# Differential attention without a reciprocal of the softmax sums, and a narrower transpose of its result

### What does this kernel compute?

```python
# x: (16, 1024, 256), 16 heads, each with two softmaxes over head dimension 8, values of 16
probs = softmax(q @ k.T)                      # (b, 32, s, s)
probs = probs.reshape(b, 16, 2, s, s)
w = probs[:, :, 0] - lam * probs[:, :, 1]
attn = w @ v                                  # (b, 16, s, 16)
rms = rsqrt(mean(attn * attn, axis=-1) + EPS) # EPS = 1e-5
attn = attn * rms * subln_g * (1 - LAMBDA_INIT)
# then @ Wo, a layer norm and a residual, and an expert layer with routing
```

### What does the change do?

The two halves are multiplied crosswise: the first half by the softmax sum of the second, the second half by the scaled sum of the first, so the result is larger than before by the product of both sums. The epsilon under the root is multiplied with the square of that product. The result holds two query blocks of 16 values side by side in 32 columns, where it held one block and 16 zero columns, and its transpose has 256 columns instead of 512. The store writes 32 partitions of each quarter in one transfer, in an order that puts the two blocks where they belong.

```diff
--- before.py
+++ after.py
@@ -485,12 +485,12 @@
             zeros, negated, rest = sb("zeros", [P, BLK]), sb("negated", [P, BLK]), sb("rest", [P, BLK])
             parts = sb("parts", [P, PARTS, BLK], BF16)
             sums_t = sb("sums_t", [P, 2, BLOCKS, BLK])
-            inverse = sb("inverse", [P, 2, BLOCKS])
-            normed, attn_t = sb("normed", [P, 2, BLOCKS, VD]), sb("attn_t", [P, BLOCKS, BLK])
+            scaled_s1, both = sb("scaled_s1", [P, BLOCKS]), sb("both", [P, BLOCKS])
+            normed, attn_t = sb("normed", [P, 2, BLOCKS, VD]), sb("attn_t", [P, BLOCKS // 2, 2, VD])
             attn, square = sb("attn", [P, BLOCKS, VD]), sb("square", [P, BLOCKS, VD])
             mean_eps, rms = sb("mean_eps", [P, BLOCKS]), sb("rms", [P, BLOCKS])
             sixteen_eps, minus_half = sb("sixteen_eps", [P, BLOCKS]), sb("minus_half", [P, BLOCKS])
-            out = sb("out", [P, 2, HALF])
+            out = sb("out", [P, 2, HALF // 2])
             lam_in, lam_prod = sb("lam_in", [P, 4, HD]), sb("lam_prod", [P, 2, HD])
             lam_dot, lam_exp, neg_lam = sb("lam_dot", [P, 2]), sb("lam_exp", [P, 2]), sb("neg_lam", [P, 1])
             ps_e = ctx.enter_context(nc.psum_tensor("at_ps_e", [P, SLOTS, HALF], F32))
@@ -506,11 +506,10 @@
                                                            sem("sums_read"))
             tries_done, max_done, max_turned, split_done = (sem("tries_done"), sem("max_done"), sem("max_turned"),
                                                             sem("split_done"))
-            max_stored, inverse_done, attn_done, out_done = (sem("max_stored"), sem("inverse_done"), sem("attn_done"),
-                                                             sem("out_done"))
+            max_stored, attn_done, out_done = sem("max_stored"), sem("attn_done"), sem("out_done")
             out_stored, pool_step = [sem("out_stored0"), sem("out_stored1")], sem("pool_step")
-            ONES = 5
-            SPLIT_STEPS, FINISH_STEPS = 4, 10
+            ONES = 4
+            SPLIT_STEPS, FINISH_STEPS = 4, 14
             block = ctx.enter_context(nc.Block())
 
             @block.sync
@@ -541,8 +540,9 @@
                     sp.wait_ge(out_done, n + 1)
                     for g in range(QUAD):
                         rows = self.attn_scr[bass.ds(2 * VD * n + VD * (g // 2), VD)]
-                        sp.dma_start(rows[:, (g % 2) * HALF:(g % 2 + 1) * HALF],
-                                     out[32 * g:32 * g + VD, u % 2]).then_inc(out_stored[u % 2], 16)
+                        columns = rows[:, (g % 2) * HALF:(g % 2 + 1) * HALF]
+                        sp.dma_start(columns.rearrange("v (s c) -> s v c", s=2),
+                                     out[32 * g:32 * g + 32, u % 2]).then_inc(out_stored[u % 2], 16)
 
                 def turn(n, u, load, rows):
                     if rows:
@@ -570,7 +570,6 @@
             @block.gpsimd
             def _(pool):
                 nc.gpsimd.memset(v[:, :, :, VD * TILES:], 1.0).then_inc(ones_set, 1)
-                nc.gpsimd.memset(attn_t[:], 0.0).then_inc(ones_set, 1)
                 nc.gpsimd.memset(zeros[:], 0.0).then_inc(ones_set, 1)
                 nc.gpsimd.memset(sixteen_eps[:], VD * EPS).then_inc(ones_set, 1)
                 nc.gpsimd.memset(minus_half[:], -0.5).then_inc(ones_set, 1)
@@ -593,18 +592,26 @@
                 def finish(n, base):
 
 
-                    pool.wait_ge(inverse_done, n + 1)
-                    nc.gpsimd.tensor_tensor(inverse[:, 1], inverse[:, 1], neg_lam[:].to_broadcast([P, BLOCKS]),
+                    s1, s2 = sums_t[:, 0, :, VD], sums_t[:, 1, :, VD]
+                    pool.wait_ge(sums_read, 2 * n + 2 + 1)
+                    nc.gpsimd.tensor_tensor(scaled_s1[:], s1, neg_lam[:].to_broadcast([P, BLOCKS]), ALU.mult).then_inc(
+                        pool_step, 1)
+                    nc.gpsimd.tensor_tensor(both[:], s1, s2, ALU.mult).then_inc(pool_step, 1)
+                    nc.gpsimd.tensor_tensor(normed[:, 0], sums_t[:, 0, :, 0:VD], s2.unsqueeze(2).to_broadcast([P, BLOCKS, VD]),
                                             ALU.mult).then_inc(pool_step, 1)
                     pool.wait_ge(pool_step, base + 1)
-                    nc.gpsimd.tensor_tensor(normed[:], sums_t[:, :, :, 0:VD],
-                                            inverse[:].unsqueeze(3).to_broadcast([P, 2, BLOCKS, VD]),
+                    nc.gpsimd.tensor_tensor(normed[:, 1], sums_t[:, 1, :, 0:VD],
+                                            scaled_s1[:].unsqueeze(2).to_broadcast([P, BLOCKS, VD]),
                                             ALU.mult).then_inc(pool_step, 1)
                     pool.wait_ge(pool_step, base + 2)
+                    nc.gpsimd.tensor_tensor(both[:], both[:], both[:], ALU.mult).then_inc(pool_step, 1)
+                    pool.wait_ge(pool_step, base + 4)
                     nc.gpsimd.tensor_tensor(attn[:], normed[:, 0], normed[:, 1], ALU.add).then_inc(pool_step, 1)
-                    pool.wait_ge(pool_step, base + 3)
+                    pool.wait_ge(pool_step, base + 5)
+                    nc.gpsimd.tensor_tensor(both[:], both[:], sixteen_eps[:], ALU.mult).then_inc(pool_step, 1)
+                    pool.wait_ge(pool_step, base + 6)
                     nc.gpsimd.tensor_tensor(square[:], attn[:], attn[:], ALU.mult).then_inc(pool_step, 1)
-                    step = 4
+                    step = 8
                     width = VD // 2
                     while width:
                         pool.wait_ge(pool_step, base + step)
@@ -612,11 +619,14 @@
                                                 ALU.add).then_inc(pool_step, 1)
                         step, width = step + 1, width // 2
                     pool.wait_ge(pool_step, base + step)
-                    nc.gpsimd.tensor_tensor(mean_eps[:], square[:, :, 0], sixteen_eps[:], ALU.add).then_inc(pool_step, 1)
+                    nc.gpsimd.tensor_tensor(mean_eps[:], square[:, :, 0], both[:], ALU.add).then_inc(pool_step, 1)
                     pool.wait_ge(pool_step, base + step + 1)
                     nc.gpsimd.tensor_tensor(rms[:], mean_eps[:], minus_half[:], ALU.pow).then_inc(pool_step, 1)
                     pool.wait_ge(pool_step, base + step + 2)
-                    nc.gpsimd.tensor_tensor(attn_t[:, :, 0:VD], attn[:], rms[:].unsqueeze(2).to_broadcast([P, BLOCKS, VD]),
+                    nc.gpsimd.tensor_tensor(attn_t[:].rearrange("p b s v -> p s b v"),
+                                            attn[:].rearrange("p (s b) v -> p s b v", s=2),
+                                            rms[:].rearrange("p (s b) -> p s b", s=2).unsqueeze(3).to_broadcast(
+                                                [P, 2, BLOCKS // 2, VD]),
                                             ALU.mult).then_inc(attn_done, 1)
 
                 def turn(n, rows, base):
@@ -677,14 +687,10 @@
                     dve.wait_ge(sums_done, GROUPS * n + TILES * (c + 1) + E_GROUPS)
                     nc.vector.transpose(sums_t[:, c].rearrange("p b d -> p (b d)"), ps_o[:]).then_inc(sums_read, 1)
 
-                def invert(n):
-                    dve.wait_ge(sums_read, 2 * n + 2 + 1)
-                    nc.vector.reciprocal(inverse[:], sums_t[:, :, :, VD]).then_inc(inverse_done, 1)
-
                 def turn_out(n, u):
                     dve.wait_ge(attn_done, n + 1)
                     dve.wait_ge(out_stored[u % 2], 16 * QUAD * ((n + 2 - u % 2) // 2))
-                    nc.vector.transpose(out[:, u % 2], attn_t[:].rearrange("p b d -> p (b d)")).then_inc(out_done, 1)
+                    nc.vector.transpose(out[:, u % 2], attn_t[:].rearrange("p b s v -> p (b s v)")).then_inc(out_done, 1)
 
                 def period(n, u, g, tries, rows=True, last_quad=True, this_quad=True):
                     if tries:
@@ -695,8 +701,6 @@
                         turn_maxima(n + 1, u + 1, 0)
                     if g == LAG - 1 and last_quad:
                         turn_sums(n - 1, 1)
-                    if g == LAG and last_quad:
-                        invert(n - 1)
                     if g == HEAD - 1 and last_quad:
                         turn_out(n - 1, u - 1)
                     if g == TILES + LAG - 1 and this_quad:
```

### What does the profiler show before the change?

How to read it: one execution, slowest core, us unless ns; L and a number is a source line. 1 busy time by engine, 2 the same in 40 slices (tenths; PEclk the granted TensorE clock), 3 DMA queues, 4 the chain that set the end, 5 groups by cost and what they waited for, 6 DMA issues and landing times. The chain is left out here.

```text
span 6380.1 us, 136852 instructions
## 1 busy us (share of the span) xinstructions
PE 5795.0 (91%) x36560; PEld 1822.4 (29%) x36560; DVE 5873.7 (92%) x6456; ACT 4714.8 (74%) x8950; POOL 1943.1 (30%) x3270
## 2 busy tenths in 40 slices
PE   7776999999999999999999999999999999996766
PEld 4442222222222222222222222222222222224424
DVE  7998999999999999999999999999999999976716
ACT  4553888888888888888888888888888888883313
POOL 6774222222222222222222222222222222225506
PEclk8887999999999999999999999999999999998877
DMA  4554122222222222222222222222222222205598
GB/s 141 153 153 137 38 49 49 49 49 49 49 49 49 49 49 49 49 49 49 49 49 49 49 49 49 49 49 49 49 49 49 49 49 49 49 18 185 194 322 280
DMA packets 435693, 491.11 MB, mean 77 GB/s; under 512 B 106451, under 2 KB 288883, under 8 KB 435171
## 3 DMA queue, kind: packets, MB, share of 16 engines
q1 hardware_dynamic: 434147, 483.60, 32.0%
q10 hardware_dynamic: 1024, 0.53, 0.0%
HBM read 360.60 MB, written 123.21 MB: 76 GB/s over the span
## 5 line engine op out<-in xcount | busy, mean ns | idle before, releaser
L652 ACT ACTIVATE at_e<-at_ps_e 128x512 f32<-128x512 f32 x8192 | 4232.9, 602 | 873.8 <-PE at_ps_e L750 873.7
L666 DVE TENSOR_REDUCE at_largest<-at_ps_m 128x1 f32<-128x1024 f32 x4096 | 4776.2, 1211 | 88.0 <-PE at_ps_m L777 28.5
L777 PE MATMUL at_ps_m<-k_stack,q_stack 48*128 48x512 bf16 x8192 | 2718.6, 386 | 171.5 <-DVE at_largest L666 125.9
L750 PE MATMUL at_ps_e<-q_stack,k_stack 51*128 51x512 bf16 x8192 | 2471.2, 382 | 72.7 <-ACT at_e L652 41.9
L765 PE MATMUL at_ps_o<-at_e,at_v 128*32 128x512 f32 x16384 | 2246.5, 620 | 1.2 <-issue 1.2
L750 PEld LDWEIGHTS at_ps_e<-q_stack,k_stack 51*128 51x128 bf16 x8192 | 625.9, 94 | 2412.8 <-ACT at_e L652 2180.9
L582 POOL TENSOR_TENSOR at_negated<-at_zeros,at_largest_t 128x32 f32<-128x32 f32 x256 | 64.5, 252 | 3173.5 <-DVE at_largest_t L673 3173.5
L777 PEld LDWEIGHTS at_ps_m<-k_stack,q_stack 48*128 48x128 bf16 x8192 | 621.2, 93 | 953.3 <-DVE at_largest L666 915.1
L765 PEld LDWEIGHTS at_ps_o<-at_e,at_v 128*32 128x32 f32 x16384 | 450.3, 149 | 525.1 <-issue 331.9
L617 POOL TENSOR_TENSOR at_rms<-at_mean_eps,at_minus_half 128x16 f32<-128x16 f32 x128 | 372.6, 2911 | 10.0
L430 PE MATMUL pr_ps_q<-pr_xn_t,pr_w 128*128 128x512 f32 x512 | 236.3, 605 | 4.6 <-issue 4.0
(11 more groups left out here) (128 smaller groups left out, 3105.3 us busy)
## 6 DMA issues: line engine op xcount, KB each, us to landing
k_stack<-k_parts SPq DMA_DIRECT2D x1536, 64.0 KB
q_stack<-q_parts SPq DMA_DIRECT2D x256, 192.0 KB
q_stack<-q_parts SPq DMA_DIRECT2D x256, 128.0 KB
w_first<-in_w SPq DMA_DIRECT2D x32, 1024.0 KB, 11.7
ex_w_second<-in_w SPq DMA_DIRECT2D x32, 1024.0 KB, 12.7
q_parts<-pr_parts SPq DMA_DIRECT2D x96, 256.0 KB, 2.9
k_parts<-pr_parts SPq DMA_DIRECT2D x96, 256.0 KB, 2.9
pr_x_in<-in_x SPq DMA_DIRECT2D x16, 1024.0 KB, 6.3
```

What stands on the lines that cost most here:

```text
L652: nc.scalar.activation(e[:, j % E_BUFS], ps_e[:, (HALVES * u + j) % SLOTS], ACT.Exp, scale=SCALE).then_inc(exp_done, 1)
L666: nc.vector.reduce_max(largest[:, u % 2, j // SIDE, j % SIDE:j % SIDE + 1], ps_m[:, j % 2], AX.X).then_inc(max_done, 1)
L750: nc.tensor.matmul(ps_e[:, (HALVES * u + j) % SLOTS], k_stack[rows, u, pair, c, kt * P:(kt + 1) * P], q_stack[rows, u, pair, c, half * HAL ...
L777: last = nc.tensor.matmul(ps_m[:, j % 2, half * HALF:(half + 1) * HALF], q_stack[rows, u, pair, c, t * P:(t + 1) * P], k_stack[rows, u, pa ...
```

### How fast was the old version?

| | before |
|---|---|
| median of 3 runs | 6379.37 us (6378.02 to 6382.0) |
| profiled execution, its own time | 6382.48 us |
| its span | 6380.1 us |
| VectorE busy | 5873.7 us (92%) |
| TensorE matmuls busy | 5795.0 us (91%) |
| ScalarE busy | 4714.8 us (74%) |
| GpSimd busy | 1943.1 us (30%) |

### Did it help?

The edit hardly moved the run time (-0.49%).

The changed kernel takes 6348.47 us, the median of five runs (6341.92 to 6353.0), against 6379.37 us for five runs of the kernel before (6375.19 to 6384.17). The ratio is 0.9951, 95% interval 0.9936 to 0.9965: faster by 31 us, about half of the 59 us that were forecast.

A forecast was written before the change was run, and what follows sets the result against it. VectorE was taken to pace attention; 0.25 us for the reciprocal plus 0.27 for the transpose, 0.52 us a quad over 125 quads, gave 65 us or 6314 us. With about a tenth off: 6320 us, range 6302 to 6364 us.

The forecast's parts named there:

- half of the result's transpose: VectorE's queue in attention: 256 columns instead of 512 take about 0.43 us instead of 0.70, saving 0.27 us a quad.
- the term of the reciprocal: VectorE's queue in attention: the reciprocal held it 0.25 us, and its removal saves that much a quad.
- The tenth taken off for TensorE's say: Attention's long stretches: reductions 1.18 us apart in ten, 1.11 in two, so about a tenth off the 65 us.
- the longer chain on GpSimd stays off the path: GpSimd's normalisation: about 1.5 us more, starting about 2.5 us earlier, with 3.1 us of room before the result's transpose.
- the stores run beside the work: Result stores: they move the same bytes in shorter pieces, beside the work; no cost in us was given.
- The share of busy time: VectorE in attention, 3000 to 3400 us: reductions alone fill 375.5 us, idle 6.6 us, so it paces the work.

### Why was the prediction right on the side and twice too large in the gain?

- Forecast: attention is paced by VectorE, so each quad pays back what leaves VectorE's queue, 0.25 us for the reciprocal and 0.27 us for half of the result's transpose, less a tenth; 6320 us. Measured: 6348.47 us, 31 us less and not 59. The side and the range held; the term of the reciprocal was mis-sized, 0.25 us in the sum and 0.03 us measured.
- **The main cause of the measured gain is the narrower transpose.** With it alone, and the reciprocal kept, the kernel took 6349.66 us, 29 us less than before (ratio 0.9950, 95% interval 0.9934 to 0.9967), and a quad 39.60 us instead of 39.86: 0.27 us, the whole of what the transpose gave up. In the kernel before it is followed by a small transpose and the 512-column transpose of the sums, with only four reductions in between, and all of them run at VectorE's own pace (2.24 us per two). The two buffers of the tries do not cover that row of extras, so TensorE stopped for VectorE, 3.0 us behind the start of each 512-column transpose, 0.28 to 0.40 us each. The 256-column transpose has no such stop: one of three a quad went with the wide form (31 to 20 in ten quads).
- **The reciprocal was worth 0.03 us a quad, not 0.25.** With it alone gone the kernel took 6373.78 us, 5 us less than before with an interval of the ratio that ends at 1.0 (0.9981 to 1.0), and a quad 39.83 us. Four reductions behind the reciprocal TensorE sets the pace, 2.42 us per two reductions, and VectorE waits a little at each second one. What it was spared it waited, from the fourth reduction behind the transpose of the sums on. With a reciprocal of the same size put back at a quiet place of the changed kernel, the time was 6346.77 us and the quad the same 39.56 us.
- The tenth taken off for TensorE's say was the right thought and far too small. The prediction had seen that ten reductions in a row come 1.18 us apart and two in a row 1.11, and applied it to the sum as a whole. It belongs to the place: nothing off where the engine stays behind until TensorE stops, nearly everything off where it catches up with TensorE first. By place the sum is 0.27 + 0.03 = 0.30 us, against 0.31 measured for the whole change.
- The forecast that the longer chain on GpSimd stays off the path held: it ends 5.3 us before the transpose that reads it, where it was 3.1 us before the change. It began 2.5 us earlier, as forecast, and grew by less than the 1.5 us that were estimated, from 8.4 to 8.7 us.
- The forecast that the stores run beside the work held in attention and not at its end. From the first to the last matmul of the tries the change saves (5705.1 - 598.7) - (5663.8 - 595.6) = 38.2 us, but the median fell by 31 and the span of the profiled executions by 33.9. A store takes 0.63 us to issue instead of 0.35, and the next stage begins 5.9 us behind the last transpose instead of 4.2. All four kernels with the narrow result have 5.7 to 5.9 us there and both with the wide one 4.2, so 1.7 us come with the narrow result and its stores. The rest of what was given back lies in the first product of the routing, 269.1 us instead of 262.4 in single executions, and has no shown cause; with the stores cut in halves the median was 6346.86 us, no clear difference.
- The share of busy time misled in size, not in side. In "Perfetto Trace Analysis", section "Identifying the Most-Contended Engine", the Trainium skill advises to optimize the engine with the highest occupancy first. That agrees in side: VectorE had 98% between 3000 and 4000 us and relief there made the kernel faster. The 0.03 us for the reciprocal show that a saving on that engine can still be worth an eighth of its size.

### What carries over to other kernels?

Where two engines hand over small buffers and both are near their limit, as here, read the distances between starts and not the durations or the idle time, and follow them on from the instruction that is to go. If they stay as short as the engine ever makes them until the other engine stops, as behind the result's transpose, the saving counts in full. If they grow longer before that, as four reductions behind the reciprocal, the other engine sets the pace again and the saving is waited away. A stop of the other engine that stands next to an instruction is often owed to an earlier one; only taking one of them out tells. Extra work on such an engine belongs one at a time into the stretches where it keeps the other's pace: there 0.26 us were free.

### What did the runs show of the hardware?

- A reduction of 1.21 us can start 1.11 us after the last one. A wait for TensorE of up to 1.283 - 1.109 = 0.17 us hid in that overlap and is counted neither as idle time nor as a longer duration: the profile gave VectorE 6.6 us of idle time in ten quads, of which 2.0 for TensorE, while the distances show waits of some 0.15 us at every second reduction of the quiet stretches.
- A transpose on VectorE costs 702 ns for 512 columns and 435 ns for 256, so 1.04 ns a column and, by estimate from these two, a fixed part of about 170 ns. The Trainium skill, "Vector Engine (DVE) Microarchitecture Reference", section "The reshape front-end and per-opcode configuration", has one element per cycle per lane for it; with the 0.96 GHz of the Trainium skill's page "Trainium Kernel Development and Optimization", section "NeuronCore Architecture", 256 columns come to 267 ns by estimate, and 702 - 435 = 267 ns agrees.
- The normalisation in two multiplications of 256 elements took 0.65 + 0.62 us on GpSimd where one of 512 took 1.06, and a multiplication of 16 elements 0.22 us.
- A store of the same 32 KB took 0.35 us to issue from 16 partitions and 0.63 us from 32, and half of it from 16 partitions 0.31 us.
